# Retention on 64-row groups of the tensor array, its order of work, and weights prepared beside the first pair

## Chip, cores and metric

One core of one Trainium2 chip. The metric is device time of the whole kernel in microseconds; three runs of the kernel before gave 401.46, 401.65 and 401.70, median 401.65.

## The reference, cut to what matters

Eight sequences of 512 tokens, width 256. A gated retention layer with 16 heads of 16, whose keys and values are the context, then a gated feed-forward part of three blocks.

```python
def retention(Q, K, V):                      # per head of 16
    q, k = xpos(Q), xpos(K, downscale=True)  # rotation and scale by position
    D = where(n >= m, gamma[h] ** (n - m), 0)
    return (einsum("bhsd,bhtd->bhst", q, k) * D) @ V
def ffn(h):
    for blk in range(3):
        y = h @ W1.T + bias1                 # W = dequantised 4-bit + low-rank product
        y = gelu(layernorm(y) * g + b)
        h = y @ W2.T + bias2 + h
    return h
x = x + tanh(g_xattn) * retention(layernorm(x), ctx, ctx)
x = x + tanh(g_ffn) * ffn(layernorm(x))
```

## The kernel before

Everything is float32 unless said. The eight sequences go in four pairs (`PAIRS`), a pair has two slots s (one sequence each), a slot four units of 128 tokens, a unit two chunks of 64. Each engine has its own instruction order, written out by hand in a function `pair(p, more)` per engine; semaphores join them. There are eight PSUM banks.

Queries and keys: rotation, scale and decay are one multiplication by a table `tab` and an addition of pairs. For the first pair VectorE makes queries (`prepare_first_q`, L525, L535), GpSimd keys (`prepare_k`, L238, L242); for later pairs both are made by GpSimd during the feed-forward part, from queries that ScalarE has centred (`centre_queries`, L395). TensorE transposes them (`transpose_qk`, L712), ScalarE evacuates (`evacuate_qk`, L385, L386). SP then spreads the queries by DMA, eight a slot, into `q_wide`, which has one block of 512 columns per head of a half, zero outside the head's 16 rows.

Retention of a unit on TensorE, in halves f of 8 heads: `scores` (L728), for each chunk one matmul with the 64 keys as weights and eight heads' queries as 512 moving columns; `intra_chunk` (L762), eight matmuls a half with the values of a head as 32 weight columns; `update_state` (L746), eight matmuls of 32x32 a chunk, which add keys times values to the state in PSUM; `to_tokens`, which adds what comes from the state (L781) and from inside the chunk (L785, with the constant `pick`) into token order. VectorE masks and evacuates scores (L571) and state (L583), and makes x1 as x plus gated output (residual, L592) with its statistics (L543, L549). ScalarE evacuates `intra` (L358).

Way into the feed-forward part: h of slot 0 is transposed in two halves (`h_half_to_features`, L792) among the last units, then `linear1` of slot 0 in four 128-token tiles of about 1 us (L827, L828, L836), then `h_to_features` for slot 1 (L792), which needs x1 of the last units normalised (residual L592, `inverse_std` on GpSimd L270, L272, L276, `normalise_x1` L343). The blocks alternate between slots: `linear1`, statistics, `inverse_std`, `scale_y1` (L350), transposes (L854), `gelu` (L376) into a rounded and an exact copy, their difference `u_lo` (L604), `linear2` (L867, L873) with the weights w2 split in a high and a low part, and `residual_h` (L611). The results are transposed back (L883) and put out by VectorE (`output`, L617). `transpose_next` makes room for the next pair's queries and keys among the blocks.

Before the first pair stand all weights: dequantised by ScalarE (L467), scaled by VectorE (L680), the low-rank products from TensorE (`lora_product`, L943) added by VectorE (L686, L689), w2 split (L479, L324), w1 centred (L483).

What sets the order at the start is this, ahead of the pairs on TensorE:

```python
            pe.wait_ge(w_ready, 2 * LAYERS)
            for p in range(PAIRS - 1):
                pair(p, True)
```

## Time and profile before

| what | value |
|---|---|
| profiled execution, device time | 402.06 us |
| its span | 400.0 us |
| PE busy | 352.8 us (88%) |
| DVE busy | 287.3 us (72%) |
| ACT busy | 204.4 us (51%) |
| POOL busy | 217.1 us (54%) |
| HBM read, written | 14.46 MB, 4.19 MB |
| granted TensorE clock | 0.998 |
| residual L592, mean | 483 ns |
| statistics L543, L549, mean | 428 ns, 166 ns |
| multiply L238, add L242 on POOL, mean | 1301 ns, 752 ns |
| spread of values L366, mean | 1054 ns |
| add low-rank product L686, L689; w2 difference L324, mean | 680 ns, 410 ns; 1278 ns |
| bias centring L661, L664, L667, busy | 1.1, 0.3, 0.9 us |
| loads of x, ctx, median from issue to landing | 3.6, 4.7 us |
| load of const, issued at 0.73, to landing | 2.8 us |

PE is TensorE, DVE VectorE, ACT ScalarE, POOL GpSimd; L728 is line 728. A matmul in float32 is two instructions, a transpose one. Durations of matmuls overlap, since matmuls on different parts of the array run at once; to price them one compares starts. Of the profiled execution 2.1 us lie outside the span.

### The profile page before, as it was taken

To read this page: it belongs to the slowest core of one execution; us is meant where nothing else is said; L and a number is where in the kernel's file an instruction comes from. 1 tells how busy PE (TensorE), PEld (TensorE's weight loads), DVE (VectorE), ACT (ScalarE), POOL (GpSimd) and SP (SyncE) were. 2 spreads that over 40 slices of the span, in tenths; PEclk is the share of its full clock that TensorE was granted. 3 is DMA by queue.
4 is the path that set the end of the run, shared out by engine and by line. 5 is a ranking of instruction groups with operands and counts; after the bars stand their busy time and mean duration, and the time that the engine had idled before them with its cause. 6 is when DMAs were issued, how large, how long until landed. Compare 5 with 4: busy or idle time off the path is not lost.

```text
span 400.0 us, 10117 instructions
## 1 busy us (share of the span) xinstructions
PE 352.8 (88%) x4152; PEld 250.3 (63%) x4152; DVE 287.3 (72%) x690; ACT 204.4 (51%) x397; POOL 217.1 (54%) x286
## 2 busy tenths in 40 slices
PE   0344499989999999989999999889999999999984
PEld 0222155668888555768887555678887455788772
DVE  2799777689864877788856777789666777556655
ACT  4446612366777503356767313367777203566561
POOL 7699901777778311878778114678777012223320
PEclk9999999999999999999999999999999999999999
DMA  8964212030030243030030423110020600000003
GB/s 258 374 154 85 32 24 87 27 106 2 0 54 0 32 131 109 2 106 0 2 54 0 89 75 108 38 69 2 6 47 2 157 5 4 2 0 2 1 2 105
DMA packets 17372, 23.51 MB, mean 59 GB/s; under 512 B 1837, under 2 KB 14253, under 8 KB 16942
## 3 DMA queue, kind: packets, MB, share of 16 engines
q1 hardware_dynamic: 16592, 22.03, 20.2%
q10 hardware_dynamic: 734, 0.83, 0.8%
q8 instruction: 33, 0.54, 0.6%
q14 instruction: 13, 0.11, 0.1%
HBM read 14.46 MB, written 4.19 MB: 47 GB/s over the span
## 4 chain that ended last, share of the span: by engine, by line
PE 68%; DVE 16%; ACT 6%; DMA 3%; issue 3%; POOL 2%; SPq 0%; DVEq 0%; POOLq 0%; ACTq 0%
PE bank L728 15%; PE bank L828 8%; PE bank L867 7%; PE bank L836 7%; PE bank L762 6%; PE bank L854 5%; PE bank L781 4%; PE bank L873 4%; PE bank L785 3%; DMA tab<-in_tables 3%; DVE u_lo L604 3%; ACT u_hi L376 3%; PE bank L827 3%; PE bank L792 2%; PE bank L746 2%
## 5 line engine op out<-in xcount | busy, mean ns | idle before, releaser
L270 POOL TENSOR_TENSOR ve<-mv,eps 128x2 f32<-128x2 f32 x64 | 15.9, 249 | 141.4 <-DVE mv L549 141.1
L728 PE MATMUL bank<-q_wide,kT 128*64 128x512 f32 x256 | 70.1, 622 | 7.7 <-DVE w L686 7.7
L543 DVE BATCH_NORM_STATS2 st<-bank 128x6 f32<-128x256 f32 x96 | 36.4, 420 | 28.0 <-PE bank L836 28.0
L828 PE MATMUL bank<-w,h 128*128 128x256 f32 x192 | 56.3, 380 | 0.0
L571 DVE TENSOR_TENSOR shared<-bank,const 128x512 f32<-128x512 f32 x64 | 44.1, 690 | 16.1 <-PE bank L728 15.8
L272 POOL TENSOR_TENSOR rs<-ve,minus_half 128x2 f32<-128x2 f32 x64 | 52.7, 823 | 5.0
L350 ACT ACTIVATE zn<-bank,rs 128x256 f32<-128x256 f32 x96 | 40.1, 470 | 29.5 <-POOL rs L272 29.5
L358 ACT ACTIVATE u_exact<-bank 128x256 f32<-128x256 f32 x32 | 12.3, 384 | 83.3 <-PE bank L762 83.3
L836 PE MATMUL bank<-w,h 128*128 128x256 f32 x192 | 53.9, 379 | 0.0
L238 POOL TENSOR_TENSOR k_prod<-ctx,tab 128x512 f32<-128x512 f32 x32 | 41.6, 1301 | 14.9 <-DMA ctx<-in_ctx 14.8
L762 PEld LDWEIGHTS bank<-shared,v_chunk 128*32 128x32 f32 x1024 | 17.4, 110 | 51.5 <-DVE shared L571 27.3
L376 ACT ACTIVATE u_hi<-bank,vec 128x512 fp32r<-128x512 f32 x48 | 34.7, 773 | 22.8 <-PE bank L854 22.8
L611 DVE SCALAR_TENSOR_TENSOR h<-bank,vec,h 128x512 f32<-128x512 f32 x48 | 33.8, 745 | 12.5 <-PE bank L873 12.5
L867 PE MATMUL bank<-u_hi,w_hi 128*128 128x512 f32 x96 | 42.0, 438 | 0.7 <-ACT u_hi L376 0.7
L604 DVE TENSOR_TENSOR u_lo<-u_exact,u_hi 128x512 fp32r<-128x512 f32 x48 | 32.3, 697 | 13.5 <-ACT u_exact L376 13.5
L867 PE MATMUL bank<-u_hi,w_lo 128*128 128x512 f32 x96 | 37.9, 395 | 0.0
L836 PEld LDWEIGHTS bank<-w,h 128*128 128x128 f32 x192 | 34.9, 190 | 3.9
L712 PE MATMUL bank<-const,qr 128*128 128x128 f32 x64 | 14.4, 312 | 25.5 <-POOL kr L242 16.5
L376 ACT ACTIVATE u_exact<-bank,vec 128x512 f32<-128x512 f32 x48 | 34.7, 780 | 0.0
L828 PEld LDWEIGHTS bank<-w,h 128*128 128x128 f32 x192 | 29.1, 192 | 8.6
L854 PE MATMUL bank<-const,zn 128*128 128x128 f32 x192 | 29.1, 274 | 1.9 <-ACT zn L350 1.9
L251 POOL TENSOR_TENSOR q_prod<-qr,tab 128x512 f32<-128x512 f32 x24 | 30.6, 1276 | 0.0
(81 smaller groups left out, 696.4 us busy)
## 6 DMA issues: line engine op xcount, KB each, us to landing
x<-in_x SPq DMA_DIRECT2D x8, 512.0 KB, 3.6
ctx<-in_ctx SPq DMA_DIRECT2D x8, 512.0 KB, 4.7
q_wide<-qT SPq DMA_DIRECT2D x64, 64.0 KB, 2.4
out<-zn SPq DMA_DIRECT2D x8, 512.0 KB, 4.5
tab<-in_tables SPq DMA_DIRECT2D x2, 1024.0 KB, 11.1
shared<-in_scales SPq DMA_DIRECT2D x2, 768.0 KB
x<-in_qweights SPq DMA_DIRECT2D x1, 1024.0 KB, 14.7
zn<-in_qweights SPq DMA_DIRECT2D x1, 512.0 KB, 14.0
```

Source lines behind the costliest of these rows:

```text
L238: pool.tensor_tensor(k_prod[:, t % 2], ctx[:, s, t, :].unsqueeze(1).broadcast_to([P, 2, D]), tab[:, t, 2:4, :], ALU.mult).then_inc(k_mul, 1)
L272: pool.tensor_tensor(rs[:, s, d], ve[:, s, d], minus_half[:, 0:2], ALU.pow).then_inc(ln_rs, 1)
L350: act.activation(zn[:, s, 2 * d + i, :], bank[2 * s + d][:, i * D:(i + 1) * D], ACT.Identity, scale=rs[:, s, d, i:i + 1]).then_inc(zn_read ...
L376: act.activation(dst[:, f, :], bank[4 + 2 * s + f][:, :], ACT.Gelu, bias=vec[:, 1, blk, f:f + 1], scale=vec[:, 0, blk, f:f + 1]).then_inc( ...
L571: dve.tensor_tensor(sT[:, i % 2], bank[i % 2][:, :].rearrange("p (h n) -> p h n", h=HH), causal.unsqueeze(1).broadcast_to([P, HH, C]), ALU ...
L604: dve.tensor_tensor(u_lo[:, f], u_exact[:, f], u_hi[:, f].bitcast(F32), ALU.subtract).then_inc(u_lo_ready[f], 1)
L728: last = pe.matmul(bank[i % 2][c * C:(c + 1) * C, :], kT[:, s, f, cols], q_wide[:, s, f, :, cols], start=True, stop=True)
L762: last = pe.matmul(bank[2 + u % 2][32 * j:32 * (j + 1), g * C:(g + 1) * C], v_chunk[:, s, t, head].rearrange("p c e -> p (c e)"), sT[:, i ...
L828: pe.matmul(out, hT[s][:, 0, t * P:(t + 1) * P], w1[:, blk, 0, :], start=False, stop=False, skip_group_check=True)
L836: last = pe.matmul(out, hT[s][:, 1, t * P:(t + 1) * P], w1[:, blk, 1, :], start=False, stop=True, skip_group_check=True)
L854: last = pe.transpose(bank[4 + 2 * s + f][:, t * P:(t + 1) * P], zn[:, s, t, f * P:(f + 1) * P], ident)
L867: pe.matmul(bank[2 * s + f][:, :], w[:, blk, k, f * P:(f + 1) * P], u_hi[:, k, :], start=(i == 0), stop=False)
```

## The change

Lines that go are in the code above; here is what comes, by engine. Shapes first: the array is used in row groups of 64 partitions (`GROUPS` = 2). A key tile is kept twice, once with the odd and once with the even heads zeroed (`k_head`), and queries once more with every second 32 rows (`q_two`); so a score matmul has 64 rows, 128 weight columns and 128 moving columns, and the row groups r write different banks. Scores of a unit are evacuated in two instructions of 512, as before; the state one is half as wide. All states are kept, so their evacuation no longer waits for readers.

```diff
+        q_two = sb("q_two", [P, SLOTS, NF, 2, S])
+        k_head = sb("k_head", [P, SLOTS, NF, CHUNKS, 2, C])
+        sT = sb("sT", [P, 2, GROUPS, NF * NC * 2 * C])
+        state = sb("state", [P, SLOTS, CHUNKS, NF, GROUP_W])
...
+        def score_bank(u, r):
+            return bank[2 * (u % 2) + r]
...
+                for half in range(2):
+                    cols = slice(half * S // 2, (half + 1) * S // 2)
+                    sp.wait_ge(t_ev, 3 * (UNITS * p + T * s + T // 2 * (half + 1)))
+                    for r in range(P // PAIR_W):
+                        rows = slice(r * PAIR_W, (r + 1) * PAIR_W)
+                        sp.dma_start(q_two[rows, s, :, r % 2, cols], qT[rows, s, :, cols]).then_inc(two_in[half][s], 16)
```

GpSimd makes queries 6 and 7 of the first pair, scales the weights and takes the differences of w2, the first ahead of its block 0 work, the others (1 + s) after the two `inverse_std` of each slot of block 0, first pair only:

```diff
+                pool.wait_ge(q_centred, n - UNITS + 3)
+                if n == UNITS - 2:
+                    pool.wait_ge(q_mul, n)
...
+                if n == UNITS - 2:
+                    pool.wait_ge(q_ready, n)
...
+            def w2_less_high(b):
+                pool.wait_ge(w2_round, b + 1)
+                pool.tensor_tensor(w2_lo[:, b], w2[:, b], w2_hi[:, b].bitcast(F32), ALU.subtract).then_inc(w2_rest, 1)
...
+            for t in range(2, T):
+                prepare_q(0, 1, t)
+            for k in range(NF):
+                pool.wait_ge(scale_in[k], 16)
+            for l in range(LAYERS):
+                pool.wait_ge(w_deq, l + 1)
+                for k in range(NF):
+                    pool.tensor_tensor(weight(l)[:, k], weight(l)[:, k], w_scale[:, k, l * D:(l + 1) * D],
+                                       ALU.mult).then_inc(w_scaled, 1)
+            for j in range(2):
+                bias_less_row(j)
```

ScalarE has three evacuations per unit instead of two, and four spreads of values half as large instead of two per slot. Weights are prepared beside the units of the first pair:

```diff
+                keys = halves[:, NF:2 * NF].rearrange("p f (c n) -> p f c n", c=NC)
+                for a in range(2):
+                    act.activation(k_head[:, s, :, NC * t:NC * (t + 1), a, :], keys, ACT.Identity,
+                                   scale=const[:, C_HEAD + a:C_HEAD + a + 1]).then_inc(t_ev, 1)
...
+                    if u == UNITS - 1:
+                        for f in range(NF):
+                            evacuate_h(p, 0, f)
+                    evacuate_out(p, u)
+                    if p == 0:
+                        prepare_beside_first(u)
+                    if u == T + 1:
+                        if p >= 1:
+                            act.wait_ge(zn_moved, 16 * SLOTS * p)
...
+                if p == 0:
+                    split_w2(0)
...
+                        if p == 0 and blk == 0:
+                            split_w2(1 + s)
+                            if s == 0:
+                                centre_w1(BLOCKS - 1)
...
+            def dequantise(l):
+                act.activation(weight(l), q_int[:, NF * l:NF * (l + 1), :], ACT.Copy, bias=-1.0,
+                               scale=1.0 / 7.5).then_inc(w_deq, 1)
+            def split_w2(b):
+                act.wait_ge(w_ready, 4 * b + 4)
+                act.activation(w2_hi[:, b], w2[:, b], ACT.Copy).then_inc(w2_round, 1)
+            def centre_w1(b):
+                act.wait_ge(w1_mean, b + 1)
+                for k in range(NF):
+                    act.activation(w1[:, b, k], w1[:, b, k], ACT.Identity,
+                                   bias=w1_minus_mean[:, b, k:k + 1]).then_inc(w1_centred, 1)
+            def prepare_beside_first(u):
+                if u == 2:
+                    act.wait_ge(q_in, 16)
+                    for l in range(LAYERS):
+                        dequantise(l)
+                if u == 3:
+                    act.wait_ge(bias_centred, BLOCKS)
+                    act.wait_ge(bias_set, 1)
+                    bias_part(0)
+                if u in (T + 1, T + 2):
+                    j = u - T
+                    act.wait_ge(bias_rest, j)
+                    bias_part(j)
+                if u >= T + 2:
+                    centre_w1(u - T - 2)
...
+            act.activation(v_pair[:, :, :, :, :, :].rearrange("p s k h a e -> p (s k h a) e"),
+                           rotary[:, 0, 0, :].unsqueeze(1).broadcast_to([P, SLOTS * CHUNKS * HEADS, HD]),
+                           ACT.Copy, scale=0.0).then_inc(v_zero, 1)
```

VectorE makes the tables from `rotary` and `decay` (two DMAs on ScalarE's queue, 0.2 MB) in place of the 2 MB of `tables`, and centres the bias (nine small instructions, moved from the start) at unit 2:

```diff
+            def evacuate_scores(p, u, r):
+                pairs = NF * NC * 2
+                dve.wait_ge(score_ps, UNITS * p + u + 1)
+                if u >= 2:
+                    dve.wait_ge(out_ps, UNITS * p + u - 1)
+                dve.tensor_tensor(sT[:, u % 2, r].rearrange("p (g n) -> p g n", n=C),
+                                  score_bank(u, r)[:, :].rearrange("p (g n) -> p g n", n=C),
+                                  causal.unsqueeze(1).broadcast_to([P, pairs, C]), ALU.mult).then_inc(score_ev, 1)
...
+                dve.wait_ge(state_ps, (CHUNKS - 1) * (SLOTS * p + s) + k + 1)
+                dve.tensor_tensor(state[:, s, k + 1], state_bank[:, 0:NF * GROUP_W].rearrange("p (f n) -> p f n", f=NF),
+                                  diag16.unsqueeze(1).broadcast_to([P, NF, GROUP_W]), ALU.mult).then_inc(state_ev, 1)
...
+                for r in range(GROUPS):
+                    evacuate_scores(p, 0, r)
+                for u in range(UNITS):
+                    s, t = u // T, u % T
+                    if u == 0:
+                        evacuate_state(p, 0, 0)
+                    if p == 0 and T + 1 <= u:
+                        add_lora(2 * (u - T - 1))
+                    if u + 1 < UNITS:
+                        evacuate_scores(p, u + 1, 0)
+                    if t < T - 1:
+                        evacuate_state(p, s, NC * t + 1)
+                    if u + 1 < UNITS:
+                        evacuate_scores(p, u + 1, 1)
+                    if u >= 1:
...
+                    if u + 1 < UNITS:
+                        evacuate_state(p, (u + 1) // T, NC * ((u + 1) % T))
+                    if u >= 1:
...
+            def add_lora(l):
+                dve.wait_ge(w_scaled, NF * (l + 1))
...
+                    dve.tensor_tensor(weight(l).rearrange("p k o -> p (k o)"), bank[7][:, :],
...
+                    return
+                for k in range(NF):
+                    dve.scalar_tensor_tensor(weight(l)[:, k], bank[7][:, k * D:(k + 1) * D], 1.0, weight(l)[:, k],
...
+                dve.wait_ge(w_ready, 2 * l + 2)
+                dve.scalar_tensor_tensor(w1_minus_mean[:, l // 2], w1_sum[:, l // 2], 2.0 / D, minus_half[:, 0:NF],
+                                         ALU.mult, ALU.mult).then_inc(w1_mean, 1)
+            def prepare_beside_first(u):
+                if u == 2:
+                    centre_bias()
+            def expand_tables(t):
+                quarters = [P, 2, HEADS, HD]
+                for side, done in ((0, q_tab), (1, k_tab)):
+                    dve.tensor_tensor(tab[:, t, 2 * side:2 * side + 2].rearrange("p a (h e) -> p a h e", e=HD),
+                                      rotary[:, t, 2 * side:2 * side + 2].unsqueeze(2).broadcast_to(quarters),
+                                      decay[:, t, side].unsqueeze(1).unsqueeze(3).broadcast_to(quarters),
+                                      ALU.mult).then_inc(done, 1)
...
+            for t in range(T):
+                expand_tables(t)
+            for t in range(0, T, 2):
+                x_statistics(0, 0, t)
+                prepare_first_q(0, t)
+            for t in range(0, T, 2):
+                x_statistics(0, 1, t)
+            for t in range(2):
+                prepare_first_q(1, t, 1)
```

TensorE: the output of a unit is accumulated feature by token in bank 4 + u % 2, evacuated by ScalarE (`evacuate_out`) and transposed (`to_tokens`):

```diff
+                if t % 2 == 0:
+                    pe.wait_ge(two_in[t // 2][s], 16 * (P // PAIR_W) * (p + 1))
+                    pe.wait_ge(t_ev, 3 * (UNITS * p + u + 2))
+                if t == 0:
+                    pe.wait_ge(v_ready, 4 * (SLOTS * p + s + 1))
...
+                if u == 0 and p >= 1:
+                    pe.wait_ge(t_ev, 3 * UNITS * (p + 1))
+                if u >= 2:
+                    pe.wait_ge(score_ev, GROUPS * (UNITS * p + u - 1))
+                for f in range(NF):
+                    for c in range(NC):
+                        chunk = NC * t + c
+                        for r in range(GROUPS):
+                            rows = slice(GROUP_W * r, GROUP_W * (r + 1))
+                            col = (NC * f + c) * 2 * C
+                            last = pe.matmul(score_bank(u, r)[:, col:col + 2 * C],
+                                             k_head[rows, s, f, chunk].rearrange("p a n -> p (a n)"),
+                                             q_two[rows, s, f, :, chunk * C:(chunk + 1) * C], start=True, stop=True,
+                                             skip_group_check=True)
...
+                n = (CHUNKS - 1) * (SLOTS * p + s) + k
+                keys = slice(c * C, (c + 1) * C)
+                if n >= 1:
...
+                if s == 0 and k == 0:
+                    pe.wait_ge(t_ev, 3 * UNITS * (p + 1))
+                    if p >= 1:
+                        pe.wait_ge(o_ev, 2 * SLOTS * p)
...
+                    for g in range(GROUPS):
+                        col = f * P + GROUP_W * g
+                        last = pe.matmul(state_bank[GROUP_W * g:GROUP_W * (g + 1), f * GROUP_W:(f + 1) * GROUP_W],
+                                         kr[keys, s, t, col:col + GROUP_W], ctx[keys, s, t, col:col + GROUP_W],
+                                         start=(k == 0 and f == 0), stop=(k == CHUNKS - 2), skip_group_check=True)
...
+            def out_from_scores(p, u):
...
+                pe.wait_ge(score_ev, GROUPS * (UNITS * p + u + 1))
+                for f in range(NF):
+                    for c in range(NC):
+                        for j in range(2):
+                            for r in range(GROUPS):
+                                pair_of_heads = 2 * r + j
+                                col = ((NC * f + c) * 2 + j) * C
+                                dst = f * P + c * C
+                                pe.matmul(bank[4 + u % 2][PAIR_W * pair_of_heads:PAIR_W * (pair_of_heads + 1), dst:dst + C],
+                                          v_pair[:, s, NC * t + c, P // PAIR_W * f + pair_of_heads].rearrange("p a e -> p (a e)"),
+                                          sT[:, u % 2, r, col:col + C],
+                                          start=(t == 0 and f == 0 and c == 0), stop=(t == 0 and c == 0), skip_group_check=True)
+            def out_from_state(p, u, c):
+                s, t = u // T, u % T
+                chunk = NC * t + c
+                if c == 0 and u >= 2:
+                    pe.wait_ge(x1_ready, UNITS * p + u - 1)
+                elif u == 0 and p >= 1:
+                    pe.wait_ge(o_ev, 2 * SLOTS * p)
+                if chunk == 0:
+                    return
+                pe.wait_ge(state_ev, (CHUNKS - 1) * (SLOTS * p + s) + chunk)
+                for f in range(NF):
+                    for g in range(GROUPS):
+                        rows = slice(GROUP_W * g, GROUP_W * (g + 1))
+                        last = pe.matmul(bank[4 + u % 2][rows, f * P + c * C:f * P + (c + 1) * C], state[rows, s, chunk, f, :],
+                                         qT[rows, s, f, chunk * C:(chunk + 1) * C], start=(c == 0 and f == 0), stop=(c == 1),
+                                         skip_group_check=True)
+                if c == NC - 1:
+                    last.then_inc(out_ps, 1)
...
+                pe.wait_ge(out_ev, UNITS * p + u + 1)
...
+                    last = pe.transpose(bank[4 + u % 2][:, (NF + f) * P:(NF + f + 1) * P], outT[:, u % 2, f, :], ident)
...
+                        pe.wait_ge(t_ev, 3 * UNITS * (p + 1) + 3 * (u - 2) + 3)
...
+                scores(p, 0)
+                for u in range(UNITS):
+                    s, t = u // T, u % T
+                    update_state(p, s, NC * t)
+                    if u + 1 < UNITS:
+                        scores(p, u + 1)
+                    else:
...
+                    out_from_state(p, u, 0)
+                    if p == 0 and T + 1 <= u:
+                        lora_product(2 * (u - T - 1))
+                    if t < T - 1:
+                        update_state(p, s, NC * t + 1)
+                    if u == UNITS - 1:
...
+                    out_from_scores(p, u)
+                    if p == 0 and T + 1 <= u:
+                        lora_product(2 * (u - T - 1) + 1)
+                    out_from_state(p, u, 1)
+                    if u >= 1:
...
+                linear1(p, 0, 0, range(1))
...
+                linear1(p, 0, 0, range(1, T))
...
+                if l == 0:
+                    pe.wait_ge(lora_in, 32)
+                    pe.wait_ge(t_ev, 3 * UNITS)
+                else:
+                    pe.wait_ge(w_ready, 2 * l)
...
+                    last = pe.matmul(bank[7][:, k * D:(k + 1) * D], la[rows, l // LORA_ROWS, k * P:(k + 1) * P],
```

The SP queue now has x and ctx of both slots first, then the packed weights, the query spread of slot 0, then the scales and the spread of slot 1. `linear1` waits for w1 of its own block, `linear2` for w2 of its own. Reads of `t_ev` count three per unit.

## Rows read from the trace of the kernel before

**Rows 1.** Busy time by stages: stretch, its length, then each engine, clock, DMA

```profile
135.14:167.52 32.38, 32.29 (x738) 18.19 (x738) 24.05 (x55) 8.46 (x18) 10.04 (x16) 1.00 0.31 84
167.52:222.64 55.12, 53.07 (x300) 43.08 (x297) 41.26 (x106) 38.52 (x79) 42.24 (x57) 1.00 0.12 30
```

**Rows 2.** Timeline of PE over one unit: start, length, instructions

```profile
150.61 1.08 PE L728 MATMUL bank<-q_wide,kT 128*64 128x512 f32 x4
151.62 0.43 PE L762 MATMUL bank<-shared,v_chunk 128*32 128x64 f32 x16
151.87 0.31 PE L746 MATMUL bank<-v_chunk,kr 128*32 128x32 f32 x16
152.11 0.66 PE L781 MATMUL bank<-shared,qT 128*64 128x128 f32 x8
152.60 0.63 PE L785 MATMUL bank<-const,u_exact 128*64 128x64 f32 x16
153.06 1.03 PE L728 MATMUL bank<-q_wide,kT 128*64 128x512 f32 x4
154.02 0.43 PE L762 MATMUL bank<-shared,v_chunk 128*32 128x64 f32 x16
...
154.51 1.08 PE L728 MATMUL bank<-q_wide,kT 128*64 128x512 f32 x4
```

**Rows 3.** Timeline, transposes alone and between other shapes

```profile
85.14 1.09 PE L792 MATMUL bank<-const,zn 128*128 128x128 f32 x8 [1.28 <-ACT zn L343]
...
158.39 0.66 PE L792 MATMUL bank<-const,zn 128*128 128x128 f32 x4
...
158.98 0.65 PE L728 MATMUL bank<-q_wide,kT 128*64 128x512 f32 x2
```

**Rows 4.** Timeline before the first pair: transposes and low-rank products

```profile
18.05 0.64 PE L712 MATMUL bank<-const,kr 128*128 128x128 f32 x2
...
18.62 2.10 PE L943 MATMUL bank<-shared 32*128 32x256 f32 x12
```

**Rows 5.** Timeline of DVE in a retention stage

```profile
153.28 0.48 DVE L592 SCALAR_TENSOR_TENSOR x<-bank,row_gate,x 128x256 f32<-128x256 f32 x1 [0.51 <-PE bank L785]
153.80 0.43 DVE L543 BATCH_NORM_STATS2 st<-x 128x6 f32<-128x256 f32 x1
...
154.62 0.69 DVE L571 TENSOR_TENSOR shared<-bank,const 128x512 f32<-128x512 f32 x1
155.23 0.41 DVE L583 TENSOR_TENSOR shared<-bank,const 128x256 f32<-128x256 f32 x1
155.63 0.69 DVE L571 TENSOR_TENSOR shared<-bank,const 128x512 f32<-128x512 f32 x1
```

**Rows 6.** Timeline of DVE where the second pair begins

```profile
135.03 1.41 DVE L617 SCALAR_TENSOR_TENSOR zn<-bank,tanh_gate,x 128x512 f32<-128x512 f32 x2 [0.53 <-PE bank L883]
```

**Rows 7.** Timeline, way into the feed-forward part, second pair

```profile
166.73 0.48 DVE L592 SCALAR_TENSOR_TENSOR x<-bank,row_gate,x 128x256 f32<-128x256 f32 x1 [1.51 <-PE bank L785]
...
168.83 0.48 DVE L592 SCALAR_TENSOR_TENSOR x<-bank,row_gate,x 128x256 f32<-128x256 f32 x1
...
172.63 0.55 PE L792 MATMUL bank<-const,zn 128*128 128x128 f32 x3 [1.04 <-ACT zn L343]
```

**Rows 8.** Timeline of ACT in the blocks and at a pair's end

```profile
200.90 1.45 ACT L376 ACTIVATE u_hi<-bank,vec 128x512 fp32r<-128x512 f32 x2 [0.81 <-PE bank L854]
...
220.85 0.38 ACT L385 ACTIVATE qT<-bank 128x256 f32<-128x256 f32 x1 [1.25 <-PE bank L712]
...
221.92 2.13 ACT L366 ACTIVATE v_chunk<-ctx 64x1024 f32<-64x1024 f32 x2
```

**Rows 9.** Timeline before and at the end of the first retention

```profile
19.44 2.96 DVE L525 SCALAR_TENSOR_TENSOR q_prod<-x,minus_mean,tab 128x512 f32<-128x512 f32 x2
...
25.50 0.74 DVE L500 BATCH_NORM_STATS2 xstat<-x 128x6 f32<-128x256 f32 x2
...
45.69 1.97 PE L728 MATMUL bank<-q_wide,kT 128*64 128x512 f32 x4 [7.69 <-DVE w L686]
...
78.99 0.48 DVE L592 SCALAR_TENSOR_TENSOR x<-bank,row_gate,x 128x256 f32<-128x256 f32 x1 [1.49 <-PE bank L785]
```

354 lines of the change are left out of this document (107 added, 247 removed).

## Prediction

> **What bounds the kernel now.** I read the table by stages first [rows 1]. The reader sees TensorE busy for all of a retention stage (32.29 of 32.38 us) and for 53.07 of 55.12 us of a feed-forward stage, while VectorE has 24 and 41 us of work in them. So in retention the tensor engine sets the pace, and what counts is how long its instructions hold the array, not how long one lasts. That is read from the starts of successive groups in the timeline of one 128-token unit [rows 2]: scores at 150.61, at 153.06 and, for the next unit, at 154.51, a period of 3.90 us.
>
> From those starts I get the price of a slot. Small matmuls of different column groups run together. So x16 with 32 columns are four slots in 0.25 us (151.62 to 151.87), 0.056 each in `intra_chunk`; x16 of 32x32 are four of 0.031 (0.24 to the next start, less the change below); x8 of 64 columns by 128 are four of 0.109 (0.49 with a longer first); x16 of 64 by 64 are eight of 0.058 (0.46); x4 of the scores are two of 0.43 (the 0.96 from 153.06 to 154.02, less a change). A full transpose is 0.11: x8 last 1.09 and x4 0.66 [rows 3]. Where the width of the weights changes a hole is left: the four transposes at 158.39 need 0.44, the scores behind them start 0.59 later [rows 3]. From such pairs I take 0.10 of hole, plus a first slot made longer by the weight load that nothing hides: 0.02 with 32 columns, 0.05 with 64. Check on the old unit: scores 1.71, `intra_chunk` 0.45, state 0.22, `to_tokens` 0.41 + 0.47, four changes 0.58: 3.84, against 3.90 measured here. The method holds.
>
> **The retention unit after.** Scores: eight matmuls, 64 rows by 128 columns over 128 elements, the two row groups side by side, so 8 slots. Where width and length are equal, 64 by 64, a slot took 0.058 against the 0.054 that is half of 0.109; so 0.112 for 128 by 128, 0.90 in all. That row groups do run together is seen once: `lora_product`, on three 32-row groups, has x12 instructions over 256 elements in 2.10 us [rows 4]. They are four slots of three at 0.43 (the last lasting 0.8), not twelve in a row; the loads too must share. (They sit in a stretch in which two transposes last 0.64, as long as four do later, [rows 3, 4]: the pace of 1.2 GHz instead of 2.4, though the granted clock is given as 1.00. So 0.43 is 0.21 at full pace, and row grouping itself isn't slow.) State update: 4 slots of 0.058, 0.23, at 1.75 a unit 0.41. `out_from_state`: four slots, 0.23, 15 times in 8 units, 0.43. `out_from_scores`: 8 slots of 0.056, 0.45. `to_tokens`: two transposes, 0.22. Sum 2.41. Against it the order now changes the shape six times a unit instead of four: 0.13 to 0.16 each, and 0.21 into the scores, whose 128-column load is exposed; 0.94 in all (bounds 0 and 1.3, as no change of row groups is in the trace; I stay with the nearest, [rows 3]). Total 3.35 a unit.
>
> VectorE stands close behind. Pitches [rows 5]: a score evacuation 0.61 (154.62 to 155.23), twice; a state one 0.40 (to 155.63), now half as wide, taken at 0.28 (bounds 0.15 and 0.40), 1.75 times; residual 0.52 (a row of 0.48 and the gap to the next), statistics 0.46 plus 0.18 (means of 0.43 and 0.17 in the table above): 2.87 us. Laid out from the end of the scores at 0: TensorE ends `to_tokens` at 1.95; VectorE has evacuated by 1.8, takes the residual at 2.15 and ends the statistics at 3.4, every second time 3.75; the next scores can be read at 3.55. TensorE stays the bound, narrowly.
>
> **A later pair, retention.** The first scores run at once, but the state update behind them in TensorE's queue now waits for the previous pair's last output, and the second scores behind it. VectorE is busy with that output until 1.2 after the first scores in either kernel (135.03 plus two of 0.66, [rows 6]). Then: both halves of the first scores evacuated at 2.5, state at 2.8, second update at 3.2, outputs of unit 0 to 4.2, third update and third scores to 5.55. Then 5 units of 3.35; less 0.55 where slot 1 starts (no update, no state read); plus 5.25 for the last unit and a half, with eight transposes of h; plus 0.2 until the data are there: 27.2 to the end of `to_tokens(6)`. Before it was 135.14 to 166.7, 31.5 [rows 1, 7]. Gain 4.3 a pair, 12.9 for three (bounds per pair: 7 if only VectorE limits, and a loss of 4 as in rival b).
>
> **Way into the feed-forward part.** From residual 6 (166.73) to the transposes of slot 1 (172.63) is 5.9 us [rows 7], a chain of VectorE, GpSimd and ScalarE: residual 6, statistics, those of the next x, residual 7 at 168.83, normalisation. Moving a 0.98 us tile of `linear1` ahead of `to_tokens(7)` brings that tile's result 1.6 us after residual 6, still before the 2.1 at which VectorE asks. Cost 0 (bounds -0.5, and +0.7 if the statistics of x were short). TensorE merely idles 0.4 longer in the chain's shadow. The loads of the next pair start at the same event as before and have 10 us; they take 3.6 to 4.7 (table above).
>
> **ScalarE in the feed-forward part.** Three evacuations instead of two per unit: 0.27 more each (220.85 to 221.92 holds four, [rows 8]). The next gelu is queued behind two units' worth, 0.54; it had 0.81 of idle ahead of it at 200.90 [rows 8]. At the pair's end the last evacuations end at 222.5 instead of 221.92, and the next state update needs them at 222.7 or later. Cost 0, or 0.8 a pair where the cover is gone. The spread of values is four of half the size for two, and the query DMAs on SP's queue are 16 a pair, as before: 0.
>
> **Before the first pair.** Scores start at 45.69, after 7.7 us in which TensorE waited for weights on VectorE [rows 9]. After, 2 MB of tables are not loaded, but made by eight VectorE multiplications of 128x512 (0.68 each, from the score evacuation's 0.69, [rows 5]), 4.2 (const, issued at the same place, landed 2.8 after 0.7) to 9.7. Queries 0 and 1 stand beside GpSimd's keys: such a pair of units took 6.1 us there, from 19.44 to the next statistics at 25.50 [rows 9], against 2 x (0.68 + 0.37) alone. So 17 for these, 26 for units 2 and 3 with their statistics, 28.5 for slot 1's statistics, 31 for queries 4 and 5. GpSimd: its context is the second half megabyte to come, taken as there at 8; eight keys of 2.2 (1.30 + 0.75 and some contention) to 25.6, gates after the statistics to 30.3, queries 6 and 7 to 34.7. ScalarE is held in `centre_queries` until 28.5 with evacuations behind it, and has made them up by 36. Scores at 35.7, 10.0 earlier (bounds 31 and 41).
>
> **Beside the first pair.** VectorE gets 2.2 us of bias work and six `add_lora`, 0.68 or 2 x 0.41 with a small one behind; TensorE six products, four instructions of 0.21 (full pace, [rows 4]) and two changes, 1.15. A product waits for the add before it (one bank) and the add for its product, so the last three units become 6.2 instead of 3.35: +8.5. Bias adds 1.5 and the two late starts at half pace 1.3. GpSimd's twelve scalings (0.75 each, 45 to 54) are there in time; its bias rows behind them delay slot 0's normalisation, 0.7. From the first scores to residual 6 38.2, against 33.3 (45.69 to 78.99, [rows 9]): +4.9. The w2 differences (1.28 each) stand ahead of GpSimd's inverse deviations: +1.5 (bounds 0 and 3).
>
> **Sum**: -10.0 + 4.9 + 1.5 - 12.9 = -16.5, on the profiled execution's own 402.06 (span 400.0); the median shown lies 0.4 under it, so 385.1.
>
> **Rivals.** (a) In `out_from_state` two row groups write one bank. If they take turns, 14 calls a pair cost 0.23 more each, 12.9 in four pairs: 398. No row has two row groups in one bank (`lora_product` uses three banks); that column groups share one freely, [rows 2], speaks against it. The Trainium skill (TensorEngine Tiling (Array Packing), Gotcha 1: PSUM Pressure) says different row tiles cannot access the same bank simultaneously; no run here shows it. (b) Slower: in the scores the load of 128 columns isn't hidden behind its own row group's matmul, so a slot is 0.107 + 0.107 = 0.214. That is 0.10 x 8 x 32 units = 26, total 411; it becomes a loss from 0.176 a slot. Against it: the transposes with a load each at 0.11 [rows 3]; for it: a transpose's load may be shorter than a common one's. The Trainium skill (TensorE: Matmul & The Clock Gate, What overlaps and what doesn't) lets a load overlap only matmuls of another row group, which would give just this; the transposes of [rows 3] disagree. (c) The first pair yields nothing: contention holds the scores to 41 and weights beside retention cost 3 more: 393. (d) Changes of shape mostly hidden, VectorE the bound at 3.0: 0.35 x 32 less, 374. (e) The change doesn't do what it says, since queries 6 and 7 still stand at the end of GpSimd's queue: within (c).
>
> **Chances.** Forecast 58% (own range 379 to 391), (a) 12, (b) 9, (c) with (e) 12, (d) 9. Cutting a tenth at either end leaves 374 to 399. 0.2% is about what a measurement can tell from no change: faster by more 0.86, within it 0.03, slower 0.11, nearly all of it (b).
>
> **What would show it.** Score pairs 0.11 apart (or 0.21); unit period 3.35; `out_from_state` x8 in 0.23 (or 0.46); first scores at 35.7; the last units of the first pair 6 us apart; 5.9 us from residual 6 to the transposes of slot 1. A unit period above 3.84 makes the forecast wrong.

## The result and the profile after

The changed kernel takes 428.3 us (median of 4 executions, 423.2 to 431.4), the kernel before 401.6: a ratio of 1.058, 95% interval 1.051 to 1.065. It is slower. I had forecast 385.1. Ratios, here and below, compare only executions within 1.5% of their kernel's fastest (here 423.2 and 426.5), while medians are over all. The profiled execution took 423.19 us, its span 421.4 against 400.0.

The page of the profile, clock row and chain by engine, of the kernel after:

```profile
PEclk9999969678689999996999999988999999999998
...
PE 40%; ACT 19%; DVE 17%; POOL 16%; DMA 4%; issue 3%; ACTq 0%; POOLq 0%; SPq 0%; DVEq 0%
```

The chain of the kernel before:

```profile
PE 68%; DVE 16%; ACT 6%; DMA 3%; issue 3%; POOL 2%; SPq 0%; DVEq 0%; POOLq 0%; ACTq 0%
```

Two things are new. The granted clock falls, which had been 1.00 in both stages of [rows 1], and the chain of work that ended last runs through TensorE for 40% of the span only, where it had been 68%.

The table by stages of the kernel after, as in [rows 1]: stretch, length, busy time of PE, weight loads, DVE, ACT, POOL, then granted clock, DMA share, GB/s. Retention and feed-forward part take turns, first pair first:

```profile
38.30:85.27 46.97, 44.05 (x655) 34.07 (x655) 26.94 (x77) 17.05 (x35) 22.71 (x31) 0.83 0.26 68
85.27:158.73 73.46, 61.25 (x300) 48.58 (x298) 39.40 (x108) 47.41 (x99) 43.22 (x58) 0.88 0.09 24
158.73:185.93 27.20, 27.00 (x630) 22.35 (x631) 20.92 (x53) 8.36 (x18) 6.24 (x11) 1.00 0.32 96
185.93:246.93 61.00, 55.89 (x300) 45.38 (x298) 42.32 (x107) 43.19 (x91) 45.71 (x62) 0.94 0.10 29
246.93:274.13 27.20, 27.00 (x630) 22.35 (x631) 20.15 (x53) 8.37 (x18) 5.14 (x9) 1.00 0.30 95
274.13:335.99 61.86, 55.60 (x300) 45.12 (x298) 41.69 (x107) 43.20 (x91) 46.79 (x64) 0.94 0.10 28
335.99:363.19 27.20, 27.00 (x630) 22.35 (x631) 20.16 (x53) 8.37 (x18) 3.27 (x9) 1.00 0.19 56
363.19:421.40 58.21, 50.19 (x268) 39.74 (x265) 33.80 (x84) 29.49 (x54) 13.95 (x27) 0.97 0.06 19
```

Of the stages of before that [rows 1] does not show, these are the first retention, the first feed-forward part and that of pair 3:

```profile
45.69:79.78 34.09, 34.09 (x736) 18.71 (x737) 22.86 (x54) 11.08 (x25) 13.59 (x19) 1.00 0.21 50
79.78:135.14 55.36, 53.06 (x301) 43.13 (x297) 41.15 (x106) 39.82 (x80) 42.71 (x57) 1.00 0.12 29
...
255.81:310.76 54.95, 53.08 (x300) 43.08 (x296) 41.08 (x106) 38.25 (x78) 41.17 (x55) 1.00 0.13 30
```

Stage by stage, in us:

| stage | before | after | difference |
|---|---|---|---|
| up to the first scores | 45.69 | 38.30 | -7.4 |
| first retention | 34.09 | 46.97 | +12.9 |
| first feed-forward part | 55.36 | 73.46 | +18.1 |
| later retentions (three) | 97.68 | 81.60 | -16.1 |
| feed-forward parts of pairs 2 and 3 | 110.07 | 122.86 | +12.8 |
| the last one | 57.14 | 58.21 | +1.1 |

The sum is +21.4. So the gains are there, 23.5 us of them, and three groups of stages lose 43.8. In those TensorE is both idle longer (busy 44.05 of 46.97, 61.25 of 73.46) and busy longer for the same instructions. With the clock at 1.00 a feed-forward part has 53.3 us of TensorE work in it (e8, e10 and e16 below) and the first retention 27.0 plus six low-rank products of 1.06, 33.4. What lies above that is work at the half clock: 10.7 + 7.9 + 2.6 + 2.3 = 23.5 us. The idle time above that of before is 2.9 + 9.9 + 3.1 + 4.4 = 20.3. So about half of the loss is waiting and half is the slower pace. Not all of that pace comes behind a wait of this kernel's own making: some 3.7 us of the 10.7 are the start at half pace, from 38.3 to 45.7, and the kernel before started slowly too.

The retention unit, which took 3.90 us in [rows 2]. Timeline of PE after, one unit of the second pair:

```profile
163.13 1.16 PE L817 MATMUL bank<-q_two,k_head 64*128 64x128 f32 x16
...
164.83 0.65 PE L854 MATMUL bank<-sT,v_pair 128*32 128x64 f32 x32
165.42 0.45 PE L873 MATMUL bank<-qT,state 64*64 64x64 f32 x8
165.79 0.44 PE L883 MATMUL bank<-const,u_exact 128*128 128x128 f32 x2
166.16 0.45 PE L838 MATMUL bank<-ctx,kr 64*64 64x64 f32 x8
166.54 1.16 PE L817 MATMUL bank<-q_two,k_head 64*128 64x128 f32 x16
```

From scores to scores it is 3.41 us, and TensorE is busy in 27.00 of the 27.20 us of the stage.

Where the idle time is. Timelines of the kernel after: GpSimd, ScalarE and TensorE in the first pair's feed-forward part, then GpSimd, VectorE and TensorE on the way into the second pair's:

```profile
101.89 1.70 POOL L317 TENSOR_TENSOR w_lo<-w,w_hi 128x512 fp32r<-128x512 f32 x1 [6.38 <-ACT w_hi L499]
...
107.63 0.19 POOL L281 TENSOR_TENSOR ve<-mv,eps 128x2 f32<-128x2 f32 x1
...
108.64 0.84 ACT L376 ACTIVATE zn<-bank,rs 128x256 f32<-128x256 f32 x2 [6.03 <-POOL rs L283]
...
109.54 1.11 PE L949 MATMUL bank<-const,zn 128*128 128x128 f32 x4 [4.57 <-ACT zn L376]
...
181.71 1.28 POOL L245 TENSOR_TENSOR k_prod<-ctx,tab 128x512 f32<-128x512 f32 x1 [2.98 <-DMA ctx<-in_ctx]
...
186.13 0.48 DVE L643 SCALAR_TENSOR_TENSOR x<-bank,row_gate,x 128x256 f32<-128x256 f32 x1 [1.08 <-PE bank L883]
...
189.62 0.59 PE L931 MATMUL bank<-w,h 128*128 128x256 f32 x2
193.64 1.97 PE L889 MATMUL bank<-const,zn 128*128 128x128 f32 x8 [3.43 <-ACT zn L369]
```

Both times TensorE waits for normalised rows that ScalarE cannot make, because GpSimd has something else ahead of the inverse deviations: first a w2 difference that waits 6.38 us for ScalarE's own split, then the next pair's keys, whose context landed 2.98 us late. And both times the transposes behind the wait run at half pace: eight take 1.97 us, where eight took 1.09 in [rows 3].

### The profile page after: what moved, and what is told of

Read it like the earlier page. It is cut to its first block, busy times and chain, and to the rows that moved or that the text cites. A ratio compares the mean times of both kernels' runs of the same rounds, so it can differ in the third digit from the quotient of the medians.

```text
span 421.4 us, 9287 instructions
## 1 busy us (share of the span) xinstructions
PE 356.3 (85%) x3736; PEld 285.8 (68%) x3736; DVE 272.7 (65%) x684; ACT 222.7 (53%) x447; POOL 217.6 (52%) x301
## 4 chain that ended last, share of the span: by engine, by line
PE 40%; ACT 19%; DVE 17%; POOL 16%; DMA 4%; issue 3%; ACTq 0%; POOLq 0%; SPq 0%; DVEq 0%
PE bank L817 6%; POOL rs L283 4%; POOL k_prod L245 4%; ACT k_head L418 4%; PE bank L962 4%; PE bank L923 4%; PE bank L854 4%; PE bank L873 4%; PE bank L838 4%; ACT zn L376 4%; ACT u_hi L406 3%; PE bank L949 3%; DVE u_lo L655 3%; PE bank L931 3%; DMA ctx<-in_ctx 2%
## 5 line engine op out<-in xcount | busy, mean ns | idle before, releaser
L281 POOL TENSOR_TENSOR ve<-mv,eps 128x2 f32<-128x2 f32 x64 | 14.7, 229 | 126.1 <-DVE mv L605 126.0
L923 PE MATMUL bank<-w,h 128*128 128x256 f32 x192 | 61.5, 409 | 0.0
L931 PE MATMUL bank<-w,h 128*128 128x256 f32 x192 | 55.9, 391 | 0.0
L628 DVE TENSOR_TENSOR sT<-bank,const 128x512 f32<-128x512 f32 x64 | 43.2, 686 | 18.2 <-PE bank L817 18.1
L283 POOL TENSOR_TENSOR rs<-ve,minus_half 128x2 f32<-128x2 f32 x64 | 51.3, 801 | 5.0
L245 POOL TENSOR_TENSOR k_prod<-ctx,tab 128x512 f32<-128x512 f32 x32 | 43.2, 1349 | 10.3 <-DMA ctx<-in_ctx 10.3
L949 PE MATMUL bank<-const,zn 128*128 128x128 f32 x192 | 32.3, 295 | 14.5 <-ACT zn L376 14.5
L817 PE MATMUL bank<-q_two,k_head 64*128 64x128 f32 x512 | 40.2, 299 | 2.4 <-ACT k_head L418 1.2
L949 PEld LDWEIGHTS bank<-const,zn 128*128 128x128 f32 x192 | 25.9, 154 | 21.1 <-ACT zn L376 16.3
L931 PEld LDWEIGHTS bank<-w,h 128*128 128x128 f32 x192 | 36.3, 198 | 4.3
L923 PEld LDWEIGHTS bank<-w,h 128*128 128x128 f32 x192 | 31.8, 208 | 9.4 <-issue 1.7
L817 PEld LDWEIGHTS bank<-q_two,k_head 64*128 64x128 f32 x512 | 33.7, 200 | 5.6 <-issue 3.6
```

The costliest lines, as they stand in the source:

```text
L245: pool.tensor_tensor(k_prod[:, t % 2], ctx[:, s, t, :].unsqueeze(1).broadcast_to([P, 2, D]), tab[:, t, 2:4, :], ALU.mult).then_inc(k_mul, 1)
L283: pool.tensor_tensor(rs[:, s, d], ve[:, s, d], minus_half[:, 0:2], ALU.pow).then_inc(ln_rs, 1)
L628: dve.tensor_tensor(sT[:, u % 2, r].rearrange("p (g n) -> p g n", n=C), score_bank(u, r)[:, :].rearrange("p (g n) -> p g n", n=C), causal. ...
L817: last = pe.matmul(score_bank(u, r)[:, col:col + 2 * C], k_head[rows, s, f, chunk].rearrange("p a n -> p (a n)"), q_two[rows, s, f, :, chu ...
L923: pe.matmul(out, hT[s][:, 0, t * P:(t + 1) * P], w1[:, blk, 0, :], start=False, stop=False, skip_group_check=True)
L931: last = pe.matmul(out, hT[s][:, 1, t * P:(t + 1) * P], w1[:, blk, 1, :], start=False, stop=True, skip_group_check=True)
```

## The experiments

Theory A: order in the queues makes TensorE idle, above all on GpSimd. Theory B: the idle stretches cost more than their length, as TensorE goes on at half pace. Rival to both: the work added beside the first pair is simply what it costs. The kernel before ran beside each with a median of 401.1 to 401.5 us.

**e1_w2_behind**, GpSimd's `w2_less_high` behind the query preparation of its place:

```
                        inverse_std(p, ln_event(blk + 1, s, 1))
-                       if p == 0 and blk == 0:
-                           w2_less_high(1 + s)
...
                            what(p + 1, slot, t)
+                       if p == 0 and blk == 0:
+                           w2_less_high(1 + s)
```

> The changed kernel with one move on GpSimd: in block 0 of the first pair the difference of w2 stands behind the two queries or keys of that slot, not ahead of them. Theory A (GpSimd's queue order makes the waits): the two idle stretches of TensorE in the first pair, 5.66 us before the transposes at 109.5 and 5.08 before those at 124.3, go to under 1 us each, the half pace after each of them too; the first pair's feed-forward part falls from 73.5 to about 60 us, the kernel by 11 to 14. Theory B (the row groups themselves pull the clock down, waits are its consequence): idle stretches stay over 3 us, total within 3 us of the changed kernel's.

Measured: 416.2 us, ratio 1.037 (1.033 to 1.042). Table by stages of e1, first feed-forward part:

```profile
90.01:154.63 64.62, 58.45 (x300) 45.97 (x298) 40.31 (x108) 47.06 (x99) 42.99 (x58) 0.93 0.10 27
```

73.46 has become 64.62: two instructions of 1.3 to 1.7 us in the wrong place were worth 8.8, waiting and slower pace together. It is short of the 60 expected: a wait of 2.56 us before the transposes at 100.2 stayed, and half pace from 99.3 to 106.2. The first retention, which the edit does not touch, took 51.8 us here instead of 47.0.

**e2_keys_apart**, two of the next pair's keys moved behind slot 1's inverse deviations, and **e3_both**, e2 with e1:

```
-               for t in range(T - 1) if more else []:
-                   prepare_k(p + 1, 0, t)
+               if more:
+                   prepare_k(p + 1, 0, 0)
                for d in range(2):
                    inverse_std(p, ln_event(0, 1, d))
                    if more and d == 0:
-                       prepare_k(p + 1, 0, T - 1)
+                       prepare_k(p + 1, 0, 1)
...
+                       for t in (T - 2, T - 1) if more and (blk, s) == (0, 0) else ():
+                           prepare_k(p + 1, 0, t)
```

> The changed kernel with the next pair's four slot 0 keys on GpSimd spread out: one before slot 1's inverse deviations, one between them, two behind the inverse deviations of block 0, slot 0. Theory A: from residual 6 to the transposes of slot 1 falls from 7.5 to about 5.9 us in pairs 2 and 3, the idle of TensorE before them from 4.0 to about 2.4; if that keeps the clock at full pace, the feed-forward parts of pairs 2 and 3 fall from 61.0 and 61.8 to 57, the kernel by 8 to 10 with them. Theory B: idle shrinks by 1.6 but the half pace stays, feed-forward 59.4.

> Both moves on GpSimd together. Theory A: the sum of the two, 20 us less than the changed kernel, 405 to 409, so still some 1% slower than before, since the first pair's retention (47.0 against 34.1 us) stays. Theory B: over 418.

Measured: e2 431.8 us, ratio 1.076 (1.072 to 1.080); e3 416.8, 1.029 (1.024 to 1.034). Table by stages of e2, second pair's feed-forward part:

```profile
198.17:257.57 59.40, 53.97 (x301) 43.20 (x298) 43.45 (x107) 43.06 (x91) 46.62 (x61) 1.00 0.10 29
```

The wait before slot 1's transposes did shrink, from 4.0 to 2.2 us between starts, and the clock held. But the keys and queries now stand together ahead of block 0's next inverse deviations, and TensorE waited 1.7 us there, in three pieces (212.7 to 215.6): 61.0 went to 59.4 only. The kernel as a whole showed nothing of it, since its first retention took 53.5 us instead of 47.0, although nothing was changed in it. That was the first sign that this stage varies by itself. e3's stages were 53.6 (first retention), 65.7 (first feed-forward part) and 60.3 (that of pair 2), and its median lies above the 405 to 409 expected.

**e4_filler**, four products that nobody reads ahead of slot 1's transposes, in pairs 2 and 3:

```
                linear1(p, 0, 0, range(1, T))
+               for i in range(4) if p in (1, 2) else []:
+                   pe.matmul(bank[3][:, :], ident, hT[0][:, 0, :], start=True, stop=True, ...)
```

> The changed kernel, with four matmuls of 128 by 128 over 512 elements that nothing reads, in the idle stretch before the transposes of slot 1, in pairs 2 and 3 only. Nothing waits less. If the half pace after that stretch comes from TensorE having nothing to do in it, the granted clock of both feed-forward parts rises from 0.94 to 1.00 and each is 2 us shorter (61.0 to 59, 61.8 to 59.5). If the half pace comes from the retention work before it, nothing changes or the 3.4 us of filler add to the time.

Measured: 417.7 us, ratio 1.041 (1.036 to 1.046). Table by stages of e4, feed-forward parts of pairs 2 and 3:

```profile
183.71:241.79 58.08, 56.62 (x309) 44.91 (x306) 42.60 (x107) 43.03 (x91) 45.29 (x62) 1.00 0.11 30
...
268.99:329.05 60.06, 56.75 (x308) 44.90 (x306) 42.79 (x107) 43.01 (x91) 47.22 (x64) 1.00 0.11 29
```

TensorE does more here (56.6 and 56.8 busy against 55.9 and 55.6) and the stages are 2.9 and 1.8 us shorter than in the changed kernel. So the half pace is a cost of its own. It can be read more directly, since the fall does not come in every execution: e1 has the same code as the changed kernel in pair 2 and nearly the same wait before slot 1's transposes (3.38 us against 3.43), but no fall, and took 58.1 us with TensorE busy for 53.3, where the changed kernel took 61.0 with 55.9. For the same reason one trace does not show that the unread products kept the clock up; it shows what the slower pace costs.

**e8_ctx_first**, the cause instead of the cover: SyncE loads the context when the slot's last state is evacuated, ahead of x.

```
                    for s in range(SLOTS):
-                       sp.wait_ge(x1_ready, UNITS * p + T * (s + 1))
-                       load_x(p + 1, s)
+                       sp.wait_ge(state_ev, (CHUNKS - 1) * (SLOTS * p + s + 1))
                        load_ctx(p + 1, s)
+                       sp.wait_ge(x1_ready, UNITS * p + T * (s + 1))
+                       load_x(p + 1, s)
```

> SyncE loads the next pair's context of a slot as soon as that slot's last state is evacuated, and ahead of x, instead of behind x after the slot's last residual. Load theory: GpSimd waited 2.98 us for that context with the slot's inverse deviations queued behind its keys; with the context 5 us or more earlier, the keys end before the second slot's statistics, the idle stretch of TensorE before that slot's transposes (4.0 and 5.2 us) shrinks to about 1.4, the clock stays at 1.00, and the feed-forward parts of pairs 1 and 2 (61.0 and 61.9) go to 56 to 58.5; with some of it in the first pair too, the kernel 8 to 14 us below the changed one. Rival (the number of key instructions ahead sets it, not when they can start): the gap stays at 3 us or more and the parts at 59 or more.

Measured: 417.3 us (412.4 to 423.9), ratio 1.033 (1.023 to 1.044). Table by stages of e8, second pair, and behind it GpSimd's timeline, first key:

```profile
189.50:246.19 56.69, 53.33 (x300) 43.38 (x298) 42.03 (x107) 43.13 (x91) 42.75 (x58) 1.00 0.09 25
```

```profile
182.26 1.27 POOL L245 TENSOR_TENSOR k_prod<-ctx,tab 128x512 f32<-128x512 f32 x1
```

The first key starts without a wait, right behind slot 0's last inverse deviation, the clock stays at 1.00, and both parts go from 61.0 and 61.9 to 56.7. That settles pairs 2 and 3: a load that ended 3 us late cost 4.3 and 5.2 us a pair in the changed kernel, waiting and half pace together. Where the clock held in spite of the wait, as in e1's pair 2, it cost 1.5 us (58.1 against 56.7).

**The first retention.** Here it took eight kernels. **e5_warm** keeps TensorE busy with unread products in the prologue, ahead of the second slot's scores and ahead of the last transposes (128 rows, 258 columns each):

```
                transpose_qk(0, u, bank[6 + u % 2])
+               if 2 <= u < UNITS - 1:
+                   filler(2, 3)
...
+                   if p == 0 and u == T - 1:
+                       filler(6, 7)
                    if u + 1 < UNITS:
                        scores(p, u + 1)
                    else:
+                       if p == 0:
+                           filler(4, 1)
                        h_half_to_features(p, 0)
```

> The changed kernel with products that nobody reads (identity times the constants, 226 columns) in three places of the first pair only: two behind each of the prologue's transposes 2 to 6, six ahead of the scores of the second slot's first tile, four ahead of the transposes of the first slot's normalised rows. Clock theory: the first pair's retention took 46.97 us at a granted clock of 0.83 because TensorE starts it cold and falls back after each short wait; kept busy it runs at 0.95 to 1.00, and the stage is 27.2 + six products of 1.06 = 33.6, plus 1 to 3 of waits, 34.5 to 37: the kernel 10 to 13 us below the changed one. Rival (the work and waits beside it set the stage: 32-row products, VectorE's bias centring, the scaled weights): the fillers only take the place of idle time, the stage stays at 44 to 47 and the kernel within 3 us of the changed one.

**e6_scale_first** moves the loads of `w_scale` ahead of `spread_queries(0, 0)` on SyncE, **e11_bias_early** adds VectorE's `centre_bias()` ahead of the first pair:

```
+           (the two loads of w_scale)
            sp.wait_ge(two_zero, 1)
            spread_queries(0, 0)
-           (the two loads of w_scale)
            spread_queries(0, 1)
...
            dve.wait_ge(vec_in, 16)
+           centre_bias()                     # e11 alone, and not in prepare_beside_first
```

> The two loads of the weight scales stand ahead of the first slot's spread of queries on SyncE's queue instead of between the two spreads. Queue theory: the second slot's first scores (a wait of 1.2 us in the changed kernel, 3.3 in e4_filler, ended by the spread of queries) no longer wait, GpSimd's scaling of the weights starts up to 3 us earlier, and the half pace that follows the wait goes: first retention 47.0 to 40 to 44. Rival: the scales are on nobody's path, first retention 46 to 48.

> e6_scale_first with one more edit: VectorE centres the bias (3.9 us) ahead of the first pair instead of behind its third tile. In e6 TensorE waited 2.4 us there for a state evacuation and then ran at half pace from 60.7 to 94 without being idle for more than 1.1 us. Clock theory: with that one wait gone the first retention goes from 54.1 to 37 to 42, at a clock above 0.9; the rest of the kernel unchanged: 414 to 420. Rival (the stage is slow because of the 32-row products and what stands beside it): 50 to 54.

Measured: e5 419.5 us, ratio 1.047 (1.041 to 1.052); e6 430.8, 1.073 (1.071 to 1.076); e11 417.6, 1.041 (1.036 to 1.045). Table by stages, first retention of e5:

```profile
39.26:85.84 46.58, 44.36 (x675) 34.80 (x675) 28.06 (x77) 18.09 (x36) 22.64 (x31) 0.85 0.27 70
```

And in e5, from 43.02 on TensorE had been busy without a gap for 31.9 us when the pace fell a second time, behind its fourth low-rank product. Timeline of PE:

```profile
73.86 1.13 PE L1059 MATMUL bank<-lbt,la 32*128 32x256 f32 x4
74.92 0.69 PE L873 MATMUL bank<-qT,state 64*64 64x64 f32 x8
```

First retention of e6:

```profile
39.63:93.68 54.05, 51.15 (x655) 38.76 (x655) 27.95 (x77) 17.12 (x35) 22.62 (x31) 0.69 0.10 29
```

Timelines of VectorE and TensorE in e6, where its long stretch begins:

```profile
56.37 2.38 DVE L732 TENSOR_SCALAR zn<-zn,bias_mv 65x256 f32<-65x256 f32 x3
...
60.68 0.69 PE L837 MATMUL bank<-ctx,kr 64*64 64x64 f32 x8 [2.44 <-DVE state L634]
```

And the first retention of e11:

```profile
38.42:79.51 41.09, 39.69 (x655) 30.75 (x655) 24.32 (x68) 16.86 (x35) 22.51 (x31) 0.89 0.13 37
```

e5 missed: its first scores did run at full pace, but a wait for `k_head` of 2.2 us came behind them, and the pace fell at 44.2. e6 missed: the wait for queries was gone, but VectorE's bias work kept a state back for 2.44 us, and TensorE then ran at half pace from 60.6 to 98.2, idle for 0.4 of these 37.6 us. e11 removed that one wait and the stage fell to 41.1, inside the range that the clock theory gave.

But why over 37 us? **e12_pause** puts a wait of the same kind into the second pair's retention, where no low-rank product stands, and **e13_pause_before** into the old retention:

```
                    if p == 0:
                        prepare_beside_first(u)
+                   for dst, src in ((u_lo[:, :, :], qT[:, 0]), (u_hi[:, :, :], qT[:, 0]), (hT[1][:, :, :], qT[:, 0]),
+                                    (u_exact[:, 0, :], qT[:, 0, 0])) if (p, u) == (1, 2) else ():
+                       dve.tensor_tensor(dst, src, src, ALU.add)
```

and in e13:

```
                        x1_statistics(p, u - 1)
+                   for n in range(7) if (p, i) == (1, 5) else ():
+                       dve.tensor_tensor(u_exact[:, 1, :], qT[:, 0, 0], qT[:, 0, 0], ALU.add).then_inc(idle_sum, 1)
+                       dve.wait_ge(idle_sum, n + 1)
```

> The changed kernel with four idle sums on VectorE (some 4 us, results used by nobody) behind the third tile of the second pair's retention, a stage without low-rank products that took 27.2 us at full clock. Clock theory: TensorE waits 2 to 3 us, then goes on at half pace for most or all of the 15 us of full-pace work left: 27.2 + 2.5 + 8 to 15 = 38 to 45. Rival (only with the 32-row products does it stay slow): it is back at full pace within some 5 us, 31 to 34.

> The kernel before with seven idle sums on VectorE (some 4 us, results used by nobody) behind the evacuation of the sixth half tile of the second pair's retention; its counterpart for the new retention is e12_pause, where such a pause cost 7.3 us (34.5 instead of 27.2): 2.9 of waiting and 4.4 of half pace over the next 10 us. Theory that half pace after a wait is a property of any retention: the stage goes from 32.4 to 38 to 42, with a stretch of granted clock below 1.00. Rival (the old retention, which is spread over row groups of 32 and buffered otherwise, takes the pause without falling): 33 to 36, clock 1.00.

Measured: e12 433.4 and 425.7 us, e13 407.9 in its one execution, too few for a verdict on the kernels. The stages are what counts. Timeline of PE in e12, then the stage in its table by stages, and the same stage in that of e13:

```profile
184.42 0.45 PE L841 MATMUL bank<-ctx,kr 64*64 64x64 f32 x8 [2.84 <-DVE state L635]
...
186.90 2.08 PE L820 MATMUL bank<-q_two,k_head 64*128 64x128 f32 x16
```

```profile
166.01:200.48 34.47, 31.43 (x630) 25.89 (x631) 24.30 (x57) 8.33 (x18) 10.70 (x16) 0.85 0.24 75
```

```profile
135.66:174.40 38.74, 33.84 (x737) 19.30 (x737) 28.80 (x62) 8.44 (x18) 10.33 (x16) 0.96 0.26 70
```

In e12 the stage grew by 7.3 us, to 34.5: the wait, and 10.2 us at half pace (185.9 to 196.1), 4.4 us lost. It came back by itself, so the rival of that expectation was nearer. In e13 the wait was longer, 4.9 us, and half pace lasted from 153.5 to 156.9, 3.4 us: 1.6 us lost. So a fall is no property of the new retention. Whether it lasts longer in it these two single cases do not show: in e4 and e14 it was also over after 3.4 us there.

**e9_beside** takes away every cause known by then and leaves the weights beside the first pair (the edits of e1 and e8, the loads of e6, the bias of e11, ScalarE's dequantising and first bias part in the prologue, its normalising ahead of its bias work, unread products in the prologue). Of its edits, ScalarE's:

```
            act.wait_ge(vec_in, 16)
+           act.wait_ge(q_in, 16)
+           for l in range(LAYERS):
+               dequantise(l)
+           act.wait_ge(bias_centred, BLOCKS)
+           act.wait_ge(bias_set, 1)
+           bias_part(0)
```

**e14_full_rows** is e9 with one call changed. The products take other data, so the weights are not the reference's:

```
-                   last = pe.matmul(bank[7][...], la[rows, l // LORA_ROWS, k * P:(k + 1) * P], lbt[rows, ...], ...)
+                   last = pe.matmul(bank[7][...], tab[:, l % T, 0, k * P:(k + 1) * P], tab[:, l % T, 1, :], ...)
```

> Weights still beside the first pair, with the four causes found so far taken away together: w2_less_high behind the query preparation (e1_w2_behind), context loaded first (e8_ctx_first), the scale loads ahead of the first spread of queries, the centring of the bias on VectorE, the dequantising and the first bias part on ScalarE moved ahead of the first pair, ScalarE's normalising of slot 0 ahead of its bias work, and two unread products behind each of transposes 2 to 6. Theory (idle stretches by order of the queues, each multiplied by the half pace after it): first retention 27.2 + 6 x 1.06 + 1 to 3 = 35 to 37 at full clock, first feed-forward part 58 to 62, pairs 1 and 2 at 27.2 + 56.7, the last 27.2 + 58.2: 40 + 36 + 60 + 167.8 + 85.4 = 389, between 385 and 395. Rival (work beside the first pair itself slows it, 32-row products among it): the first retention stays at 44 or more and the kernel at 400 or more.

> e9_beside with the six low-rank products (32 rows of weights by 256 columns, twice each) replaced by products of the same shape over all 128 rows, on other data, so that the weights are not the reference's. In e9 the clock fell at 65.7 us with TensorE never idle, 0.3 us behind the second product, and stayed at half until 89.2, all through the others; the first retention took 48.1 us. Row theory: it is the products on 32 rows that TensorE neither holds nor regains its clock through; with 128 rows the first retention takes 34 to 38 us at a clock of 0.93 or more and the kernel 388 to 393. Rival (any work of that length in small pieces, or the load on the other engines, does it): the stage stays at 44 or more and the kernel at 398 or more.

Measured: e9 403.8 us (397.4 to 404.9, too wide for a verdict against 401.4); e14 396.3, ratio 0.988 (0.983 to 0.994). Both lie above what was expected of them (385 to 395 and 388 to 393), and in e9 its rival was right. Timeline of PE in e9, then the first retention in the table by stages of e9 and in that of e14:

```profile
64.27 1.13 PE L1050 MATMUL bank<-lbt,la 32*128 32x256 f32 x4
65.32 0.50 PE L868 MATMUL bank<-qT,state 64*64 64x64 f32 x8
65.75 0.69 PE L878 MATMUL bank<-const,u_exact 128*128 128x128 f32 x2
66.36 0.69 PE L833 MATMUL bank<-ctx,kr 64*64 64x64 f32 x8
66.99 2.08 PE L812 MATMUL bank<-q_two,k_head 64*128 64x128 f32 x16
```

```profile
38.12:86.19 48.07, 45.67 (x656) 34.83 (x656) 23.81 (x68) 18.81 (x38) 22.55 (x31) 0.71 0.16 46
```

```profile
38.27:76.59 38.32, 35.20 (x656) 27.96 (x656) 23.96 (x68) 18.40 (x37) 22.59 (x31) 0.96 0.20 57
```

The five lines of the timeline have no idle time between them, and yet from 65.5 on everything takes up to twice as long: the fall came behind two products on 32 rows, with TensorE busy for all of the 23.5 us before. With products of the same shape on 128 rows (e14) the clock was 1.00 from 47.2 us through all six of them, and the stage was 9.8 us shorter. **e17_e6_full_rows** is the same change in e6, where the wait of 2.4 us stays:

> e6_scale_first with its low-rank products over all 128 rows and on other data, as in e14_full_rows, so that the weights are not the reference's. In e6 TensorE waited 2.4 us at 58.2 and then stayed at half pace for 33 us, first retention 54.1 at a clock of 0.69. The wait stays here. Row theory: half pace ends within some 10 us of the wait, as in e12_pause (10.3 us) where no product on 32 rows followed; first retention 42 to 46 us, the kernel 10 us or so below e6 (430.8). Rival (e14 was a lucky execution): 50 to 55 us, kernel at 426 or more.

Measured: 421.4 us, ratio 1.050 (1.046 to 1.054), against 430.8. First retention, table by stages of e17:

```profile
38.33:82.46 44.13, 40.28 (x655) 31.79 (x655) 26.93 (x77) 16.80 (x34) 20.82 (x30) 0.88 0.12 35
```

The length of the stage alone would prove little, as it varies from one execution to the next: e12's first pair is that of the changed kernel, and took 54.7 us instead of 47.0. The stretches at half pace inside it say more. Here they are for the first retentions and e12's second, read from the granted clock, which is 0.5 in them, with the low-rank products that began inside each:

| kernel | at half pace, us | lasts | products inside |
|---|---|---|---|
| e4 | 54.3 to 57.7 | 3.4 | none |
| e14 | 43.8 to 47.2 | 3.4 | none |
| changed | 52.4 to 59.2 | 6.8 | none |
| e1 | 51.5 to 58.3 | 6.8 | none |
| e5 | 44.2 to 51.0 | 6.8 | none |
| e5 | 74.9 to 81.8 | 6.8 | none, but unread ones on 128 rows |
| e9 | 41.7 to 48.5 | 6.8 | none |
| e8 | 56.1 to 66.3 | 10.2 | none |
| e12, second pair | 185.9 to 196.1 | 10.2 | none |
| e18 | 44.5 to 54.7 | 10.2 | none |
| e17 | 60.0 to 66.8 | 6.8 | one, on 128 rows |
| e17 | 77.0 to 80.4 | 3.4 | one, on 128 rows |
| changed | 76.3 to 89.9 | 13.7 | two |
| e4 | 74.8 to 88.5 | 13.7 | two |
| e8 | 80.0 to 93.7 | 13.7 | two |
| e11 | 70.2 to 83.9 | 13.7 | two |
| e1 | 68.6 to 92.5 | 23.9 | four |
| e9 | 65.6 to 89.5 | 23.9 | four |
| e2, e3 | 62.7 and 62.2, to 96.8 and 96.4 | 34.1 | all six |
| e6, e12 first pair | 60.6 and 59.6, to 98.2 and 97.2 | 37.6 | all six |

A longer stretch holds more products for no other reason than its length. What the table adds is where the stretches end. Without a product on 32 rows TensorE was back at full pace after 3.4 to 10.2 us. Not one of the ten stretches with such products ended before the sixth and last of them; all ended 5.6 to 8.0 us behind its start. This would also explain the spread of the changed kernel: at full pace four of the products ran without bringing the clock down (65 to 74 us in the changed kernel), so it would matter how near to the first of them the last fall comes.

Nor does every wait bring a fall. Of the waits between 1.8 and 2.1 us ahead of slot 1's transposes, twelve left the clock at 1.00 and five did not, in e10 with the same code each time (none in its first two pairs, a fall in the third). Among other waits both are seen as well: 3.38 in e1 and 3.10 in e16 without a fall, 3.24 in e11 and 1.20 in the changed kernel (resumed at 51.0) with one. So a wait is a risk with a price, and the price is not the same in each execution.

**The weights ahead of the first pair.** **e7_serial** makes all of them before the first scores, in a row, as the kernel before did, with the new retention; **e10_serial_ctx** is e7 with e8:

```
                transpose_qk(0, u, bank[6 + u % 2])
+           for l in range(LAYERS):
+               lora_product(l)
...
+           centre_bias()
+           for l in range(LAYERS):
+               add_lora(l)
...
+           for b in range(BLOCKS):
+               centre_w1(b)
+               split_w2(b)
```

> All weights are prepared ahead of the first pair (all six low-rank products, scaling, bias, splitting w2), as in the kernel before; the retention is the new one. Theory that the work beside the first pair is what costs: first scores at 51 to 57 us instead of 38.3, first retention 27 to 30 at a clock near 1.00, its feed-forward part 58 to 62 as in the second pair (61.0), so 14 to 18 us later at the start and 17 to 20 + 11 to 15 earlier over the two stages: the kernel 10 to 18 us below the changed one, near 410. Rival (the new retention is slow in a first pair whatever stands beside it, because of the cold start): first retention 38 or more, the kernel at or above the changed one.

> e7_serial and e8_ctx_first together: weights prepared ahead of the first pair, context loaded first. By adding their stages: 57.4 + 29.7 + 56.7 + 3 x 27.2 + 2 x 56.7 + 58.2 = 397.0, plus 2 outside the span: 395 to 401, below the kernel before. Rival (the two gains are the same idle time): 404 or more.

Measured: e7 407.3 us, ratio 1.016 (1.007 to 1.024); e10 400.0 (10 executions), 0.997 (0.995 to 0.999), both as expected. Table by stages, first retention and feed-forward part of e7:

```profile
57.41:87.08 29.67, 29.67 (x631) 24.68 (x631) 20.70 (x52) 6.62 (x15) 7.50 (x12) 1.00 0.12 38
87.08:146.20 59.12, 54.64 (x301) 44.55 (x298) 42.32 (x107) 44.42 (x92) 45.10 (x62) 0.97 0.10 30
```

Starting 19 us later than the changed kernel, e7 is through its first pair 12.5 us sooner. **e16_six_banks** keeps them ahead but not in a row: each low-rank product has a bank of its own and stands in a gap between the prologue's transposes, VectorE scales the odd matrices and GpSimd the even ones, and the context comes first.

```
                transpose_qk(0, u, bank[6 + u % 2])
+               for l in {0: (0,), 1: (1, 2), 3: (3,), 5: (4,), 7: (5,)}.get(u, ()):
+                   lora_product(l)
...
-                   last = pe.matmul(bank[7][:, k * D:(k + 1) * D], la...
+                   last = pe.matmul(bank[l][:, k * D:(k + 1) * D], la...
...
+               if p == 0 and u < 2:
+                   pe.wait_ge(w_ready, 4 * (u + 1))
```

> Weights ahead of the first pair, but not in a row as in e10_serial_ctx (first scores at 58.7 us): the six low-rank products stand in the gaps between the prologue's transposes, each in a bank of its own; ScalarE dequantises between its evacuations, VectorE scales the odd matrices and GpSimd the even ones, and the splitting, centring and bias parts of ScalarE stand behind the first units. Context loaded first, scales loaded first. Theory: adding waits only for the scaling, so the first scores come at 42 to 46 us instead of 58.7, and the first pair's stages stay at 29 to 32 and 56.6 to 58: the kernel at 385 to 391, 10 to 16 us below the kernel before. Rival (the products at 32 rows and what now stands beside the first units bring the half pace back into the first retention): first retention 38 or more, the kernel at 396 to 402.

Measured: 389.2 us (388.0 to 392.5), ratio 0.973 (0.968 to 0.978). Table by stages of e16, the first pair, and behind it the one wait of over 2 us in it:

```profile
43.32:75.18 31.86, 31.02 (x631) 25.88 (x632) 23.58 (x63) 15.24 (x30) 14.24 (x18) 1.00 0.18 54
75.18:133.05 57.87, 53.31 (x301) 43.39 (x298) 42.52 (x107) 44.31 (x92) 45.11 (x62) 1.00 0.09 25
```

```profile
82.56 1.09 PE L893 MATMUL bank<-const,zn 128*128 128x128 f32 x8 [3.10 <-ACT zn L366]
```

Sixteen score instructions still take 2.1 us at 45.95 and 1.16 at 55.8, so the first units ran at half pace. After them no stage falls to the half clock, and the later ones take 27.2 and 56.7 us as in e8; the kernel is 12 us faster than the one before. Part of that is luck in the profiled execution: its wait of 3.10 us brought no fall, while one of 2.09 at the same place in e18 did, and that part took 59.3 us instead of 57.9. **e18_six_warm**, with unread products in the prologue and two moves on VectorE and GpSimd, was meant to take the cold start away as well:

```
+               for i in range(2) if u in (2, 3, 4, 6) else ():
+                   pe.matmul(bank[5][:, 0:C_END], ident, const[:, :], start=True, stop=True, ...)
...
                    if u == 0:
                        evacuate_state(p, 0, 0)
+                   if p == 0 and u == 0:
+                       for l in range(LAYERS - 2, LAYERS):
+                           add_lora(l)
```

> e16_six_banks with three small edits: two unread products behind transposes 2, 3, 4 and 6 of the prologue; VectorE adds the last two low-rank products behind the first scores instead of ahead of them; GpSimd takes w2 less its high part for blocks 1 and 2 behind the query preparation of their place. In e16 TensorE ran at half pace from 41 to 53.5 us and waited 0.8 us for a state there, and 3.1 us ahead of the second slot's transposes. Clock theory: first retention 31.9 to 28.5 to 30.5, first feed-forward part 57.9 to 56.6, first scores at 41.5 to 43: the kernel at 384 to 387. Rival (start and retention are set by the scaling and adding of the weights): within 1 us of e16 (389.2).

Measured: 388.7 us, ratio 0.969 (0.966 to 0.972), which is e16 again. Table by stages of e18, first retention:

```profile
42.97:74.98 32.01, 31.22 (x630) 25.98 (x631) 23.52 (x63) 16.71 (x35) 14.11 (x19) 0.84 0.19 58
```

Its first scores ran at full pace, but behind waits of 0.74 us (for weights) and 0.78 (for `k_head`) it was back at half pace from 44.5 to 54.7. The stage gained nothing and the kernel is where the rival had it.

## Why the prediction was wrong

The sign was wrong: -16.5 us forecast, +21 in the profiled execution. Step by step:

- **Retention unit and later pairs: right.** 3.41 us against 3.35, with the slots as worked out: sixteen score instructions (eight matmuls) to the next group in 1.09, eight for the state read in 0.38. From the first scores to residual 6 it is 27.4 (158.73 to 186.13) against 27.2. The gain is 4.2 us a pair, where 4.3 was said. Rivals (a) and (b) did not happen. In (a) `out_from_state`, two row groups into one bank, has eight instructions lasting 0.45, exactly like `update_state`, which has but one row group at a time. Gotcha 1 of the Trainium skill's TensorEngine Tiling (Array Packing) would have made that longer; here the measurement decides.
- **Before the first pair: right in kind, 2.6 us off.** 38.3 instead of 35.7, within its bounds of 31 to 41.
- **Way into the feed-forward part: failed.** I gave it 0 (bounds -0.5 and +0.7) and wrote that the next pair's loads "have 10 us". The load began at the same event, but with retention 4 us shorter, the context behind x on one queue landed at 181.7, after GpSimd wanted it. GpSimd's keys stand ahead of slot 1's inverse deviations, and residual 6 to the transposes took 7.5 us instead of 5.9 (5.9 is right for what I had considered: e8 has 5.96). Together with the half pace behind it and 1 us or so at the pair's end the stages grew by 5.9 and 6.9. e8 takes back 4.3 and 5.2 of that by the load's place alone.
- **w2 differences: the right place, the wrong size.** +1.5 was said, with 3 as the upper bound, from the instruction's 1.28 us. I priced the instruction and not what it waits for: ScalarE's split, which stands behind gelu in ScalarE's queue. GpSimd was held for 6.38 us with inverse deviations and queries behind it. e1 gives 8.8 us for moving two of the three, half pace included.
- **Beside the first pair: the step that failed most.** 38.2 us to residual 6, measured 47.2 (38.30 to 85.52), and 54 to 55 in e6 and e12. At full pace the units were as I had said: with two products each, 5.7 us from scores to scores against 6.2. The term that failed is the half pace: I knew it from the prologue and charged it with 1.3 us, for "the two late starts". The start alone cost some 3.7 us. And it came back: behind a wait of 1.35 us in the changed kernel (and one of 1.2 before the products) and 2.4 in e6, and in e5 and e9 behind the products with no wait. Where further products began inside it, as in all of these but e5, it lasted until the last of them was done. I had read their 0.43 a slot as "row grouping itself isn't slow", which is true of a slot.
- **ScalarE**: 0 or 0.8 a pair. At the end of the second pair TensorE waited 0.42 for `k_head`, part of the 1.6 us that such a part is longer in e8 and e16 than before.

No rival named the mechanism. (c), "the first pair yields nothing", had its place and stopped at 393. The rival missing from the list was an idle stretch multiplied by the clock, though a granted clock at 1.00 in every stage of [rows 1] should have been read as a condition of the forecast. e16 measures 389.2 where I had put 385.1, but that is no support for the forecast: it makes the weights ahead of the first pair. The kernel that keeps the forecast's order and has the known waits removed is e9, at 397 to 405, and with products on 128 rows, e14, it is 396.3.

What stays open: why the clock fell behind two products in e9 and e1 and behind four in e5, while the changed kernel, e4, e8 and e11 ran four at full pace until their next wait, and why the same wait brings a fall in one execution and not in the next. The 32-row reading rests on the stretches in the table, and on two pairs of kernels (e9 and e14, e6 and e17) with one trace each, in which the rows and the data of the products were changed together.

## What to carry to other kernels

Before work is put beside a stage that keeps TensorE full, look for each wait that it may add, also where the waiting engine is another one: behind many waits of 1 to 5 us, though not all, TensorE worked on at half pace, for 3.4 to 10.2 us and up to 37.6 with low-rank products, so the wait can be the smaller part of its price. One profiled execution is not enough to price such a wait. Where a stage gets shorter, check each load issued at its end against its first reader, because the load does not get shorter with it; and price an instruction that is put into a queue by what it waits for, not by its length. Products on few rows belonged, here, into the gaps of the prologue, where nothing was lost at half pace.

## What the runs showed of the hardware that I had not expected

- At half pace (granted clock 0.5, which is 1.2 GHz instead of 2.4) TensorE did not come back to full pace while retention with products on 32 rows went on, though busy in nearly every microsecond: 37.6 us in e6, 37.2 of them busy. Without them it took 3.4 to 10.2 us. In the old retention it took 3.4 us after a wait of 4.9 (e13), in the new one 10.2 us after a wait of 2.8 (e12) and 3.4 after one of 3.3 (e4).
- It can fall without being idle: in e9 at 65.5, 0.2 us behind the second such product, and in e5 at 74.9, as the fourth ended, after 31.9 us without a gap.
- After a wait the fall can be late: in e12 TensorE resumed at 184.4 at full pace, and went over to half at 185.9. It can also stay away: after 3.38 us in e1 and 3.10 in e16.
- Two row groups that write one bank cost nothing in `out_from_state`: eight instructions of 64x64, four products, in 0.45 us, as with one row group. Here the two row groups also write different partitions.
- The granted clock is no sure sign at the start: in the changed kernel it is given as 1.00 up to 52 us, while sixteen score instructions take 2.1 us at 38.3 and 1.16 at 45.7.
